# Score products of an attention kernel in 64-row tiles of the TensorE array, issued in turn with the products for the row maxima

## The chip, the cores and the metric

The kernel runs on one core of one Trainium2 chip. The metric is the device time of one execution in microseconds (us). A core has a matrix engine (PE; its weight loads are listed apart as PEld), a vector engine (DVE), a scalar engine (ACT), a general engine (POOL) and a queue that issues transfers (SP). Each runs its own instructions in order and waits on semaphores for the others.

## What is computed

One block of a "macaron" layer on x of 8 sequences x 512 tokens x 128 channels, in float32:

```python
x = x + 0.5 * ffn(layernorm(x))      # 8 experts, the top 2 of a gate weighted
x = x + attn(layernorm(x))
x = x + 0.5 * ffn(layernorm(x))

# attn: 16 heads of 8 channels
q, k = rotary(q), rotary(k)
scores = einsum('bhqd,bhkd->bhqk', q, k) / sqrt(8)
attn = softmax(where(causal, scores, -inf))
out = einsum('bhqk,bhkd->bhqd', attn, v)
```

The change lies in the attention alone, and there in how q·k is multiplied and loaded.

## The kernel before

Three stages follow each other: the first feed-forward layer for all sequences (which also makes q, k and v), the attention, the second feed-forward layer. The attention goes over 8 sequences, and in each over 4 **slots** t = 0 to 3 of 4 heads (HG = 4). A slot has 10 banks k = 0 to 9 of 512 columns each, five for every pair of heads.

q and k are held as three bf16 parts each (PARTS = 3), whose products are summed by the contraction: all nine pairs of parts times 8 channels make 72 rows (ROWS), stacked in `qst` and `kst` on the partitions. Rows 96 to 98 (MAX_ROW) hold the three bf16 parts of a query's row maximum in `qst` and -1 in `kst`; all other rows to 128 are padding. SP's `load_stack` brings the rows of one slot from memory with 8 transfers, `load_max` the maxima with one.

Each block of scores is multiplied twice, once for the maxima and once, transposed, for the weights:

- **S** products (`s_bank`, line 439) use rows 0 to 95 and put scores with queries on the partitions into one of three banks (`sm`, banks 2, 3 and 7, in the turn S_USES). DVE's `maxima` (line 942) adds the mask and takes each row's maximum: one custom instruction per product, with an accumulator read behind it, 16 per slot.
- **ST** products (`st_bank`, line 459) use all 128 rows and put scores minus the maximum, with keys on the partitions, into one of two banks (`st`, banks 0 and 1). ACT's `exponential` (line 689) takes each bank into `prob`; POOL's `select` zeroes what is above the diagonal.

S runs 22 banks (LEAD) ahead of ST, that is two slots and two banks. PE's order is written out in `slot`: at every k the ST bank `here` and behind it the S bank `ahead`; after k = 3, 5, 7 and 9 the products with the values (`weighted`, line 473: float32, four heads in four 32-column strips of the array), at k = 1 or 3 four transposes (`to_tokens`, line 483), at k = 3 the transpose of the maxima (`max_transpose`, line 448), and once per sequence, in slot 1, `to_channels` (line 312) and `output` (line 493). DVE's own `slot` has the ten banks of maxima, after k = 1 `normalised` (lines 951 and 953), and once per sequence `add_output` (line 962).

The waits are: ST for the transferred maxima at k = 0 and for ACT to have taken the bank two before (`st_taken`); S for the stacked rows at k = 0 and for DVE to have taken the bank that used its buffer last (`s_taken`).

Of the kernel before, what the change touches and what calls it, by code (L numbers as in the profile page):

```python
# [28 lines left out]
BF16 = mybir.dt.bfloat16  # L29
# [14 lines left out]
PARTS = 3  # L44
ROWS = PARTS * PARTS * DH
MAX_ROW = 96
HG = 4
# [8 lines left out]
def build(nc, x_in, w_q, w_qs, w_k, w_ks, w_v, w_o, w_gate, b_gate, w1_in, b1_in, w2_in, b2_in,  # L56
          cos_in, sin_in, mask_in, ident_in, pad_in, b2_rows_in, out):
    ctx = ExitStack()
    with ctx:
        def sb(name, shape, dt=F32):  # L60
            return ctx.enter_context(nc.sbuf_tensor(name, shape, dt))
# [40 lines left out]
        v_win = sb("v_win", [P, 2, C, H, VW])  # L102
        qst = [sb(f"qst{i}", [P, H, T], BF16) for i in range(2)]
        kst = [sb(f"kst{i}", [P, H, T], BF16) for i in range(2)]
        prob = [sb(f"prob{i}", [P, BANKS * T]) for i in range(2)]
# [72 lines left out]
        MAX_STEP = LEAD // BANKS - 1  # L178
        STACK = 16 * 8
        PART_STORES = 16 * 2 * PARTS  # L180
# [19 lines left out]
        def exists(half, par, t, k=0):  # L200

            return not isinstance(half, int) or 0 <= 2 * half + par < B

        def prob_at(pair, head, key_tile):
# [8 lines left out]
        def _(sp):  # L213
# [18 lines left out]
            for n, stacks in enumerate((qst, kst)):  # L232
                for buf in stacks:
                    sp.dma_start(buf[ROWS:P, :, :].rearrange("r h t -> r (h t)").bitcast(U32), pad_in[n]).then_inc(pad_rows, 16)

# [12 lines left out]
            def load_stack(b, par, t):  # L248
                heads = slice(HG * t, HG * t + HG)

                def rows(n, a0, a1, r):
                    src = parts_d[b, n, a0:a1, :, heads, :] if isinstance(b, int) else \
                        parts_d[bass.ds(b, 1), n, a0:a1, :, heads, :].rearrange("o a d h t -> (o a) d h t")
                    dst = (qst, kst)[n][par][r * DH:(r + a1 - a0) * DH, heads, :]
                    sp.dma_start(dst.rearrange("r h t -> r (h t)"),
                                 src.rearrange("a d h t -> (a d) (h t)")).then_inc(stacked[par][t], 16)
                for c in range(PARTS):
                    rows(1, 0, PARTS, c * PARTS)
                    rows(0, c, PARTS, c * PARTS)
                    if c:  # L260
                        rows(0, 0, c, c * PARTS + PARTS - c)

            def load_max(half, par, t):

                sp.wait_ge(max_sb, STEPS * (2 * half + par) + t + 1)
                sp.dma_start(qst[par][MAX_ROW:MAX_ROW + PARTS, HG * t:HG * t + HG, :].rearrange("r h (c t) -> r (h c) t", c=C),
                             max_t[:]).then_inc(max_in[par][t], 16)


            store_parts(0, B - 4)  # L270
            sp.wait_ge(pad_rows, 16 * 4)
            for b in range(2):
# [34 lines left out]
        def _(pe):  # L307
# [121 lines left out]

            def s_bank(half, par, t, k):  # L430

                if k == 0:
                    pe.wait_ge(stacked[par][t], (half + 1) * STACK)
                n = SEQ_BANKS * (2 * half + par) + BANKS * t + k
                pe.wait_ge(s_taken, n + 1 + S_FREE - S_SINCE[k])
                pair, kk = divmod(k, 5)
                for hh, i, col in S_BANKS[kk]:
                    h, width = HG * t + 2 * pair + hh, (i + 1) * P
                    last = nc.tensor.matmul(sm[S_USES[k]][:, col:col + width], qst[par][0:MAX_ROW, h, i * P:(i + 1) * P],  # L439
                                            kst[par][0:MAX_ROW, h, 0:width], start=True, stop=True)  # L440
                last.then_inc(s_psum, 1)

            def max_transpose(half, par, t):
# [5 lines left out]
                                    max_parts[:, t % 2].rearrange("p a n -> p (a n)"), ident_bf[:]).then_inc(max_psum, 1)  # L449

            def st_bank(half, par, t, k):

                if k == 0:
                    pe.wait_ge(max_in[par][t], (half + 1) * MAX_LOADS)
                pe.wait_ge(st_taken, SEQ_BANKS * (2 * half + par) + BANKS * t + k + 1)
                pair, kk = divmod(k, 5)
                for hh, j, col, width in ST_BANKS[kk]:
                    h = HG * t + 2 * pair + hh
                    last = nc.tensor.matmul(st[k % 2][:, col:col + width], kst[par][:, h, j * P:(j + 1) * P],  # L459
                                            qst[par][:, h, j * P:T], start=True, stop=True)  # L460
                last.then_inc(st_psum, 1)

# [34 lines left out]
            def slot(half, par, t, beside=None):  # L497
# [4 lines left out]
                for k in range(BANKS):  # L502
                    if exists(*here):
                        st_bank(*here, k)
                    ahead = scores_ahead(half, par, t, k)
                    if exists(*ahead):
                        s_bank(*ahead)
# [668 lines left out]
def pad_rows():  # L1176

    rows = np.zeros((2, P - ROWS, H * T // 2), np.uint32)
    rows[1, MAX_ROW - ROWS:MAX_ROW - ROWS + PARTS] = 0xBF80BF80
    return rows  # L1180
# [33 lines left out]
```

## Time and profile before

| | before |
|---|---|
| median of 3 runs (lowest, highest) | 608.09 us (604.85, 608.38) |
| the profiled execution's own time | 608.06 us |
| its span | 606.3 us |
| busy: PE, DVE, ACT, POOL | 564.7, 508.4, 366.3, 243.0 us |
| moved by transfers | 36.33 MB |

The span is what the profiler saw of the program; the profiled execution's own time has 1.8 us more around it. The first feed-forward stage takes about the first 172 us, the attention runs from there to a little past 470 us, the second feed-forward stage fills the rest. A busy PE is not a PE at its peak, since the records of pipelined matmuls overlap; what a product costs the path is read in the chain of waits.

### The profile page before, as it was taken

To read this page: it belongs to the slowest core of one execution; us is meant where nothing else is said; L and a number is where in the kernel's file an instruction comes from. 1 tells how busy PE (TensorE), PEld (TensorE's weight loads), DVE (VectorE), ACT (ScalarE), POOL (GpSimd) and SP (SyncE) were. 2 spreads that over 40 slices of the span, in tenths; PEclk is the share of its full clock that TensorE was granted. 3 is DMA by queue.
4 is the path that set the end of the run, shared out by engine and by line. 5 is a ranking of instruction groups with operands and counts; after the bars stand their busy time and mean duration, and the time that the engine had idled before them with its cause. 6 is when DMAs were issued, how large, how long until landed. Compare 5 with 4: busy or idle time off the path is not lost.

```text
span 606.3 us, 15242 instructions
## 1 busy us (share of the span) xinstructions
PE 564.7 (93%) x4144; PEld 356.2 (59%) x4144; DVE 508.4 (84%) x2219; ACT 366.3 (60%) x708; POOL 243.0 (40%) x495
## 2 busy tenths in 40 slices
PE   1999999999966999999999999999988899999997
PEld 1877887788842334434443443444433398888886
DVE  4798889888888999898989989898992278888886
ACT  3555656565522777676767767677666655555552
POOL 2126554665456445444444544444452311111110
PEclk9999999999977899999999999999999999999999
DMA  8941011174381223322331333232000000000001
GB/s 241 208 91 29 25 52 52 44 122 94 91 145 46 62 59 78 81 68 55 81 79 45 76 80 65 55 80 41 2 2 4 1 1 19 18 17 17 17 19 35
DMA packets 26902, 36.33 MB, mean 60 GB/s; under 512 B 6536, under 2 KB 20872, under 8 KB 26632
## 3 DMA queue, kind: packets, MB, share of 16 engines
q1 hardware_dynamic: 24488, 34.70, 24.8%
q10 hardware_dynamic: 2368, 1.12, 0.7%
q8 instruction: 17, 0.28, 0.2%
q14 instruction: 29, 0.24, 0.2%
HBM read 27.01 MB, written 8.39 MB: 58 GB/s over the span
## 4 chain that ended last, share of the span: by engine, by line
PE 64%; DVE 21%; issue 8%; ACT 5%; DVEq 1%; POOL 1%; DMA 1%; ACTq 0%; POOLq 0%
PE bank L347 14%; PE bank L473 9%; PE bank L459 9%; PE bank L439 9%; DVE bank L942 7%; PE bank L333 5%; PE bank L335 4%; PE bank L334 4%; PE bank L312 3%; ACT prob L689 3%; DVE row_max L942 2%; PE bank L483 2%; DVE acc L861 2%; DVE x L861 1%; PE bank L493 1%
## 5 line engine op out<-in xcount | busy, mean ns | idle before, releaser
L942 DVE CUSTOM_DVE_ANT_0 bank<-bank,mask 128x512 f32<-128x512 f32 (+3 forms) x512 | 237.5, 518 | 21.9 <-PE bank L439 20.0
L689 ACT ACTIVATE prob<-bank 128x512 f32<-128x512 f32 x320 | 178.0, 597 | 81.1 <-PE bank L459 76.7
L1093 POOL TENSOR_SCALAR_AFFINE_SELECT prob<-prob 128x256 f32<-128x256 f32 x256 | 99.9, 408 | 143.0 <-ACT prob L689 142.0
L439 PE MATMUL bank<-kst,qst 96*128 96x512 bf16 (+3 forms) x512 | 125.8, 309 | 11.5 <-DVE row_max L942 6.0
L861 DVE SCALAR_TENSOR_TENSOR acc<-bank,weight,acc 128x128 f32<-128x128 f32 x384 | 111.4, 343 | 23.1 <-PE bank L347 20.8
L459 PE MATMUL bank<-qst,kst 128*128 128x512 bf16 (+3 forms) x512 | 124.8, 306 | 5.3 <-ACT prob L689 4.8
L347 PEld LDWEIGHTS bank<-w,hidden 128*128 128x128 f32 x768 | 98.9, 192 | 10.5 <-issue 2.2
L613 ACT ACTIVATE hidden<-bank,b 128x512 f32<-128x512 f32 x96 | 65.9, 691 | 63.9 <-PE bank L335 63.0
L347 PE MATMUL bank<-w,hidden 128*128 128x128 f32 x768 | 103.6, 279 | 0.4 <-DVE acc L861 0.4
L473 PE MATMUL bank<-prob,v_win 128*9 128x512 f32 (+3 forms) x1024 | 93.2, 438 | 0.1
L459 PEld LDWEIGHTS bank<-qst,kst 128*128 128x128 bf16 x512 | 40.7, 98 | 85.0 <-ACT prob L689 58.3
L439 PEld LDWEIGHTS bank<-kst,qst 96*128 96x128 bf16 x512 | 45.5, 100 | 48.5 <-DVE row_max L942 20.9
L942 DVE DVE_READ_ACCUMULATOR2_ANT row_max<- 128x1 f32 x512 | 71.6, 140 | 0.1
L333 PE MATMUL bank<-xt_f_hi,w_lo 128*128 128x512 f32 x128 | 59.9, 468 | 3.5 <-DVE b L906 1.8
L334 PE MATMUL bank<-xt_f_hi,w_hi 128*128 128x512 f32 x128 | 51.3, 400 | 0.0
L335 PE MATMUL bank<-xt_f_lo,w_hi 128*128 128x512 f32 x128 | 51.2, 400 | 0.0
L1019 POOL TENSOR_TENSOR ln_f_rstd<-ln_f_var,minus_half 128x4 f32<-128x4 f32 x16 | 16.6, 1039 | 65.9 <-DVE ln_f_var L772 65.9
L1026 POOL TENSOR_TENSOR xt_f_lo<-xt_f,xt_f_hi 128x512 fp32r<-128x512 f32 x16 | 20.5, 1283 | 49.3 <-ACT xt_f_hi L584 49.3
L347 PEld LDWEIGHTS bank<-w,prob 128*128 128x128 f32 x256 | 32.5, 191 | 7.7 <-DVE acc L861 6.0
L347 PE MATMUL bank<-w,prob 128*128 128x128 f32 x256 | 34.8, 279 | 1.2 <-DVE acc L861 1.0
L473 PEld LDWEIGHTS bank<-prob,v_win 128*9 128x9 f32 x1024 | 15.6, 88 | 30.4 <-issue 27.8
L577 ACT ACTIVATE ln_f_xn<-x,ln_f_shift,ln_f_rstd 128x128 f32 (+1 forms) x64 | 26.3, 482 | 9.2 <-DVE ln_f_shift L781 9.2
(101 smaller groups left out, 697.7 us busy)
## 6 DMA issues: line engine op xcount, KB each, us to landing
kst<-qk_parts_dram SPq DMA_DIRECT2D x96, 96.0 KB
qk_parts_dram<-qk_parts SPq DMA_DIRECT2D x48, 128.0 KB, 2.3
qst<-qk_parts_dram SPq DMA_DIRECT2D x64, 64.0 KB
qst<-qk_parts_dram SPq DMA_DIRECT2D x32, 96.0 KB
qst<-qk_parts_dram SPq DMA_DIRECT2D x64, 32.0 KB
out<-x SPq DMA_DIRECT2D x8, 256.0 KB, 2.3
qst<-in_pad SPq DMA_DIRECT2D x2, 896.0 KB
kst<-in_pad SPq DMA_DIRECT2D x2, 896.0 KB
```

The lines of the kernel that those rows point to most:

```text
L333: nc.tensor.matmul(dst, w("lo"), xt("hi"), start=True, stop=False)
L334: nc.tensor.matmul(dst, w("hi"), xt("hi"), start=False, stop=False)
L335: return nc.tensor.matmul(dst, w("hi"), xt("lo"), start=False, stop=True)
L347: last = nc.tensor.matmul(pb[e % 2][:, c * P:(c + 1) * P], hidden[e % len(hidden)][:, c * P:(c + 1) * P], w2[:, e, :], start=True, stop=True)
L439: last = nc.tensor.matmul(sm[S_USES[k]][:, col:col + width], qst[par][0:MAX_ROW, h, i * P:(i + 1) * P], kst[par][0:MAX_ROW, h, 0:width], s ...
L459: last = nc.tensor.matmul(st[k % 2][:, col:col + width], kst[par][:, h, j * P:(j + 1) * P], qst[par][:, h, j * P:T], start=True, stop=True)
L473: last = nc.tensor.matmul(pv[32 * hh:32 * hh + VW, j * P:T], v_win[:, par, j, HG * t + hh, :], prob[t % 2][:, at:at + width], start=(j == ...
L613: nc.scalar.activation(hidden[e % len(hidden)], pa[e % 2][:, :], ACT.Relu, bias=b1[:, e:e + 1]).then_inc(ffn[f]["h"], 1)
L689: nc.scalar.activation(prob[t % 2][:, k * T:(k + 1) * T], st[k % 2][:, :], ACT.Exp, scale=SCALE).then_inc(st_taken, 1)
L861: last = nc.vector.scalar_tensor_tensor(out=acc[:, c, :] if e < E - 1 else here, in0=pb[e % 2][:, c * P:(c + 1) * P], scalar=weight[:, par ...
L942: last = nc.vector.tensor_tensor_reduce(out=scores, in0=scores, in1=mask[:, T - width:T], scale=1.0, scalar=NEG, op0=ALU.add, op1=ALU.max, ...
L1093: nc.gpsimd.affine_select(out=out, in_=out, compare_op=ALU.is_ge, fill=0.0, base=0, pattern=pattern, channel_multiplier=-1).then_inc(causa ...
```

## The change

- `TERMS` lists six of the nine pairs of parts: 48 rows (ROWS) instead of 72. The three smallest are no longer computed: middle by smallest, smallest by middle and smallest by smallest. MAX_ROW becomes 61, the maxima stand in rows 61 to 63, so that one slot's stack fills 64 rows (TILE).
- `qst` and `kst` hold half the columns: slots 0 and 1 lie on partitions 0 to 63, slots 2 and 3 on partitions 64 to 127 (`row_tile`, `slots`). S products use 61 rows and ST products 64, each in a 64-row tile of the array, the upper or the lower.
- `load_stack` issues 7 transfers (STACK) instead of 8, with 384 KB instead of 576 KB a slot. The padding is loaded by 8 transfers of 16 rows x 8 KB instead of 4 of 56 rows x 16 KB.
- `both_banks` issues the products of an ST bank and an S bank one by one in turn, where `slot` had issued first the one bank and then the other. A bank has one or two products. The waits are the same, but S's wait now stands ahead of the second ST product.

What S runs ahead by is unchanged: at k = 0 to 7 the S product is of slot t + 2 and so in the other tile; at k = 8 and 9 it is of slot t + 3, which is the same tile as ST's for t = 1 and 3: 4 bank pairs of 40.

```diff
-ROWS = PARTS * PARTS * DH
-MAX_ROW = 96
+TERMS = ((0, 0), (0, 1), (0, 2), (1, 0), (1, 1), (2, 0))
+ROWS = len(TERMS) * DH
+TILE = 64
+MAX_ROW = TILE - PARTS
...
-        qst = [sb(f"qst{i}", [P, H, T], BF16) for i in range(2)]
-        kst = [sb(f"kst{i}", [P, H, T], BF16) for i in range(2)]
+        qst = [sb(f"qst{i}", [P, H // 2, T], BF16) for i in range(2)]
+        kst = [sb(f"kst{i}", [P, H // 2, T], BF16) for i in range(2)]
...
-                for c in range(PARTS):
-                    rows(1, 0, PARTS, c * PARTS)
-                    rows(0, c, PARTS, c * PARTS)
-                    if c:
-                        rows(0, 0, c, c * PARTS + PARTS - c)
+                for a0, a1, r in ((0, 3, 0), (0, 2, 3), (0, 1, 5)):
+                    rows(1, a0, a1, r)
+                for a0, a1, r in ((0, 1, 0), (0, 1, 1), (0, 2, 2), (1, 3, 4)):
+                    rows(0, a0, a1, r)
...
+            def both_banks(here, ahead, k):
+
+                here_products, ahead_products = st_products(*here, k), s_products(*ahead)
+                st_waits(*here, k)
+                st_last = next(here_products)
+                s_waits(*ahead)
+                s_last = next(ahead_products)
+                st_more, s_more = next(here_products, None), next(ahead_products, None)
+                (st_more or st_last).then_inc(st_psum, 1)
+                (s_more or s_last).then_inc(s_psum, 1)
...
-                    if exists(*here):
-                        st_bank(*here, k)
                     ahead = scores_ahead(half, par, t, k)
-                    if exists(*ahead):
+                    if exists(*here) and exists(*ahead):
+                        both_banks(here, ahead, k)
+                    elif exists(*here):
+                        st_bank(*here, k)
+                    elif exists(*ahead):
                         s_bank(*ahead)
```

On PE, these are banks k = 2 and 3 of slot 1 of the first sequence before the change (output, then operands, then the shape; S is line 439 there, ST line 459, and the waits stand in brackets):

```order
L459 MATMUL bank<-qst,kst 128x384 [waits st_taken]
L459 MATMUL bank<-qst,kst 128x128
L439 MATMUL bank<-kst,qst 128x256 [waits s_taken]
L439 MATMUL bank<-kst,qst 128x256
L459 MATMUL bank<-qst,kst 128x384 [waits st_taken]
L459 MATMUL bank<-qst,kst 128x128
L439 MATMUL bank<-kst,qst 128x512 [waits s_taken]
L448 MATMUL bank<-ident_bf,max_parts 48x128 [waits max_split,max_sb]
L473 MATMUL bank<-prob,v_win 9x512 [waits v_copied,pv_taken,causal]
L473 MATMUL bank<-prob,v_win 9x512 x3
```

The same place on PE after the change (S is line 449 there, ST line 457):

```order
L457 MATMUL bank<-qst,kst 128x384 [waits st_taken]
L449 MATMUL bank<-kst,qst 128x256 [waits s_taken]
L457 MATMUL bank<-qst,kst 128x128
L449 MATMUL bank<-kst,qst 128x256
L457 MATMUL bank<-qst,kst 128x384 [waits st_taken]
L449 MATMUL bank<-kst,qst 128x512 [waits s_taken]
L457 MATMUL bank<-qst,kst 128x128
L501 MATMUL bank<-ident_bf,max_parts 48x128 [waits max_split,max_sb]
L514 MATMUL bank<-prob,v_win 9x512 [waits v_copied,pv_taken,causal]
L514 MATMUL bank<-prob,v_win 9x512 x3
```

The products are the same in number and shape; the second ST product of a bank has moved behind the first S product and behind its wait for DVE, and everything after the pair stands as it stood.

## Rows read from the trace of the kernel before

**Rows 1.** Busy time of each engine in a stretch of the attention

```profile
core 0: us, PE busy (x) PEld busy (x) DVE busy (x) ACT busy (x) POOL busy (x), PEclk, DMA share, GB/s
310.00:350.00 40.00, 39.42 (x327) 17.01 (x325) 36.59 (x155) 27.59 (x55) 18.07 (x54) 1.00 0.25 61
```

**Rows 2.** Timeline of ACT: `take_weighted` ending slots, first and last of 21

```profile
247.09 0.59 ACT L701 COPY xt_a<-bank 128x512 f32<-128x512 f32 x1
...
423.56 0.59 ACT L701 COPY xt_a<-bank 128x512 f32<-128x512 f32 x1
```

**Rows 3.** Chain of waits, 280 to 320 us: start us, us, what

```profile
300.53 0.46 PE bank L483 x4
...
301.91 0.17 PE bank L448
302.08 0.98 PE bank L473 x8
303.05 0.33 PE bank L459 x2
303.38 0.22 PE bank L439 x2
...
304.03 0.76 PE bank L473 x8
...
313.54 0.59 PE bank L312 x4
...
315.00 0.55 PE bank L473 x8
...
316.09 1.06 PE bank L493 x8
...
317.59 0.38 PE bank L473 x8
```

**Rows 4.** Timeline of DVE without gaps: start us, us, instruction

```profile
286.04 0.46 DVE L942 CUSTOM_DVE_ANT_0 bank<-bank,mask 128x256 f32<-128x256 f32 x1
...
286.43 0.73 DVE L942 CUSTOM_DVE_ANT_0 bank<-bank,mask 128x512 f32<-128x512 f32 x1
...
287.07 0.33 DVE L942 CUSTOM_DVE_ANT_0 bank<-bank,mask 128x128 f32<-128x128 f32 x1
...
287.32 0.59 DVE L942 CUSTOM_DVE_ANT_0 bank<-bank,mask 128x384 f32<-128x384 f32 x1
...
287.84 0.73 DVE L942 CUSTOM_DVE_ANT_0 bank<-bank,mask 128x512 f32<-128x512 f32 x1
...
293.31 0.25 DVE L951 RECIPROCAL o_rcp<-bank 128x16 f32<-128x16 f32 x1
...
293.81 0.42 DVE L942 CUSTOM_DVE_ANT_0 bank<-bank,mask 128x256 f32<-128x256 f32 x1
...
318.51 0.68 DVE L962 TENSOR_TENSOR x<-bank,x 128x512 f32<-128x512 f32 x1
```

**Rows 5.** Waits, 230 to 390 us: engine line waited for, us, times, longest

```profile
PEld bank L459 <- ACT prob L689: 32.3, 59, 0.9
...
DVE bank L942 <- PE bank L439: 10.3, 24, 0.7
```

**Rows 6.** Chain of waits in the first feed-forward stage

```profile
155.29 0.89 PE bank L347 x8
```

**Rows 7.** Windows at the ends of the attention, columns as in rows 1

```profile
189.00:190.00 1.00, 0.39 (x2) 0.11 (x2) 1.00 (x7) 0.52 (x1) 1.00 (x1) 1.00 0.02 5
190.00:191.00 1.00, 0.66 (x3) 0.21 (x3) 1.00 (x6) 0.62 (x1) 1.00 (x2) 0.94 0.04 8
...
200.00:201.00 1.00, 1.00 (x3) 0.26 (x2) 0.85 (x5) 0.89 (x3) 0.41 (x1) 0.50 0.00 0
201.00:202.00 1.00, 0.87 (x7) 0.49 (x6) 1.00 (x6) 0.74 (x3) 0.00 (x0) 0.94 0.06 12
```

**Rows 8.** Chain of waits at the lower clock, 197 to 199 us

```profile
197.47 0.43 PE bank L439 x2
```

More of the change, by code:

```diff
@@ L178, in build @@
         MAX_STEP = LEAD // BANKS - 1
-        STACK = 16 * 8
+        STACK = 16 * 7
         PART_STORES = 16 * 2 * PARTS
@@ L202, in exists, with row_tile, slots @@
             return not isinstance(half, int) or 0 <= 2 * half + par < B
+        def row_tile(t):
+            return TILE * (t // 2)
+        def slots(t):
+            return slice(HG * (t % 2), HG * (t % 2) + HG)
         def prob_at(pair, head, key_tile):
@@ L233, in _ @@
                 for buf in stacks:
-                    sp.dma_start(buf[ROWS:P, :, :].rearrange("r h t -> r (h t)").bitcast(U32), pad_in[n]).then_inc(pad_rows, 16)
+                    for r in (0, TILE):
+                        sp.dma_start(buf[r + ROWS:r + TILE, :, :].rearrange("r h t -> r (h t)").bitcast(U32),
+                                     pad_in[n]).then_inc(pad_rows, 16)
             def store_parts(first, end):
@@ L428, in _, with s_products, st_products, s_waits @@
             st, sm, pv, t0, t1 = bank[0:2], (bank[2], bank[3], bank[7]), bank[4], bank[5], bank[6]
-            def s_bank(half, par, t, k):
+            def s_products(half, par, t, k):
+                pair, kk = divmod(k, 5)
+                for hh, i, col in S_BANKS[kk]:
+                    h, width = HG * (t % 2) + 2 * pair + hh, (i + 1) * P
+                    rows = slice(row_tile(t), row_tile(t) + MAX_ROW)
+                    yield nc.tensor.matmul(sm[S_USES[k]][:, col:col + width], qst[par][rows, h, i * P:(i + 1) * P],
+                                           kst[par][rows, h, 0:width], start=True, stop=True)
+            def st_products(half, par, t, k):
+                pair, kk = divmod(k, 5)
+                for hh, j, col, width in ST_BANKS[kk]:
+                    h, rows = HG * (t % 2) + 2 * pair + hh, slice(row_tile(t), row_tile(t) + TILE)
+                    yield nc.tensor.matmul(st[k % 2][:, col:col + width], kst[par][rows, h, j * P:(j + 1) * P],
+                                           qst[par][rows, h, j * P:T], start=True, stop=True)
+            def s_waits(half, par, t, k):
                 if k == 0:
@@ L435, in s_bank, with st_waits, st_bank @@
                 pe.wait_ge(s_taken, n + 1 + S_FREE - S_SINCE[k])
[L436 to L440, printed above, removed]
-                last.then_inc(s_psum, 1)
+            def st_waits(half, par, t, k):
+                if k == 0:
+                    pe.wait_ge(max_in[par][t], (half + 1) * MAX_LOADS)
+                pe.wait_ge(st_taken, SEQ_BANKS * (2 * half + par) + BANKS * t + k + 1)
+            def s_bank(*at):
+                s_waits(*at)
+                for last in s_products(*at):
+                    pass
+                last.then_inc(s_psum, 1)
+            def st_bank(*at):
+                st_waits(*at)
+                for last in st_products(*at):
+                    pass
+                last.then_inc(st_psum, 1)
+            def both_banks(here, ahead, k):
[7 more added lines that the diff above has]
+                (s_more or s_last).then_inc(s_psum, 1)
             def max_transpose(half, par, t):
@@ L449, in max_transpose @@
                                     max_parts[:, t % 2].rearrange("p a n -> p (a n)"), ident_bf[:]).then_inc(max_psum, 1)
[L451 to L461, printed above, removed]
             def weighted(half, par, t, j):
@@ L502, in slot @@
                 for k in range(BANKS):
-                    if exists(*here):
+                    ahead = scores_ahead(half, par, t, k)
+                    if exists(*here) and exists(*ahead):
+                        both_banks(here, ahead, k)
+                    elif exists(*here):
                         st_bank(*here, k)
-                    ahead = scores_ahead(half, par, t, k)
-                    if exists(*ahead):
+                    elif exists(*ahead):
                         s_bank(*ahead)
@@ L1176, in pad_rows @@
 def pad_rows():
-    rows = np.zeros((2, P - ROWS, H * T // 2), np.uint32)
+    rows = np.zeros((2, TILE - ROWS, H // 2 * T // 2), np.uint32)
     rows[1, MAX_ROW - ROWS:MAX_ROW - ROWS + PARTS] = 0xBF80BF80
```

8 lines of the change are left out of this document (5 added, 3 removed).

## Prediction

> **What bounds the kernel now.** The change touches the attention alone, so I first read the windows of a steady stretch of it. PE is busy 39.42 of 40 us, DVE 36.59, ACT 27.59, and the granted clock is 1.00, the 2.4 GHz level [rows 1]. PE and DVE are both nearly full, so the question is which of them sets the pace and how far behind the other is. The pace is in ACT's timeline: `take_weighted` ends every slot once, and 21 of them lie between 247.09 and 423.56 us [rows 2], so 20 slots take 176.47 us, 8.82 us each.
>
> Next, PE's work in one slot, priced by what each piece adds to the chain of waits [rows 3]. A bank of 512 columns costs 0.22 us, and a slot has 20 (10 S, 10 ST): 4.40. The bank behind a `weighted` block costs 0.33, so changing to the full array costs 0.11, four times a slot: 0.44. The four `weighted` blocks cost 0.98 + 0.76 + 0.55 + 0.38 = 2.67, the transposes to tokens 0.46, that of the maxima 0.17, and `to_channels` and `output`, once in four slots, (0.59 + 1.06) / 4 = 0.41. The sum is 8.55 of 8.82 us: PE sets the pace.
>
> Then DVE's work, from start to start in stretches without a gap [rows 4]: 0.39 us for a product of 256 columns (286.04 to 286.43), 0.64 for 512, 0.25 for 128, 0.52 for 384. Each form occurs four times a slot: 4 x 1.80 = 7.20. `normalised` takes 0.50 (293.31 to 293.81), `add_output` 0.68 once in four slots, 0.17. The sum is 7.87 us. So DVE stands 0.95 us a slot below the pace, and that is all that a faster PE can give. In the waits of 230 to 390 us (160 us, 18 slots), DVE waits 10.3 us for S products, 0.57 a slot, and PE's weight loads wait 32.3 us for ACT [rows 5]; part of that is in the order of the slot and not in PE's load.
>
> **What the change removes.** An S and an ST bank of different tiles can be multiplied at once. The trace of before has no two row tiles, but it has four column tiles: `weighted` at j = 0 is four float32 products of 512 columns in 0.98 us [rows 3], while four float32 products of 128 columns on the whole array take 0.89 [rows 6], so that four of 512 would take 3.56. Tiles thus run beside each other here at 3.6 of an ideal 4. I take a pair of banks at 0.22 us, the price of one; the bounds are 0.22 (nearest to the row of the column tiles) and 0.44 (no overlap at all). The fewer rows alone, 61 and 64 for 96 and 128, give PE nothing: S with 96 rows and ST with 128 cost the same 0.22.
>
> **What it adds.** The tokens' transposes, those of the maxima, `to_channels` and `output` used the same full array as S and ST did; now they lie between 64-row products. That is about three more changes of form per slot beside the four that `weighted` makes already. At 0.11 us each (0.33 against 0.22) [rows 3], they cost 0.33.
>
> The Trainium skill ("TensorEngine Tiling (Array Packing)", Key Properties) speaks against the change here: changing the tiling mode drains the engine, though changing only the tile does not. The row agrees on the first half with its 0.11 us; no run before has two row tiles, so the second half stands on the column tiles alone. By the rule and by the row the sum is the same, since the seven changes below carry that price.
>
> PE's slot afterwards: ten pairs 2.20; the one bank pair a slot (4 of 40) that shares a tile 0.22 more; seven changes 0.77; and 2.67 + 0.46 + 0.17 + 0.41 = 3.71 as before. That is 6.90 us against DVE's 7.87. **DVE becomes the bound**, and overlap of a bit over half would be enough for it (8.88 without overlap, less 1.01 of the 1.98 that the nine pairs could save).
>
> As for the new order, the second ST product now stands behind S's wait for DVE, and behind it on PE stand all later products and ACT's exponential of that bank. Six of ten ST banks have two products. ACT is then late by part of a DVE bank, 0.64 to 0.78 us, but it is busy 27.59 of 40 us [rows 1], 6.1 us a slot, and can follow DVE's pace of 7.87. S has three buffers: when DVE frees one, two filled ones, some 1.4 us of work, lie ahead of it, and the longest thing that PE does between pairs is the maxima's transpose with the first `weighted`, 0.17 + 0.98, then a pair at 0.33: 1.48. That is just about covered. If DVE is late, PE waits for it, and overlap is lost just where PE has time.
>
> The transfers fall by 192 KB a slot and one issue on SP; no wait for them stands in the chain, so I count this at nothing, and the smaller padding too (its cover is the first feed-forward stage). The maxima's transfer keeps its place, but a shorter slot leaves it less time before ST's k = 0; if it came late, PE would wait there.
>
> **The sum.** The bounds of a slot are 7.87 (DVE without a gap) and 8.82 (nothing gained). I take 8.05: DVE's floor and a third of today's 0.57 wait, since what stays is only what the order of the slot causes. Slots that hold both kinds of banks are 29 full ones (22 banks of lead leave out the last two, and one at the end is mixed with the feed-forward layer's statistics). 29 x (8.82 - 8.05) = 22.3 us. At the first slot the clock stands at 0.50 until 201.1 us [rows 7] and a bank costs 0.43 [rows 8], so hiding S gives perhaps 1 us there. In all 23.3 off the profiled execution's 608.06 us, which is the median of the runs (608.09) to 0.03: **585 us**. At DVE's floor it would be 608 - 27.6 - 1 = 579.
>
> The Trainium skill ("TensorE: Matmul & The Clock Gate", Measured speedup vs the span model) sets packed tiles at one product's time and some 4 ns for each further tile; by it the pair would stay at 0.22 us, the sum is the same, and no run before shows it for row tiles.
>
> **Rivals.**
>
> 1. *Half the gain.* The waits tie the engines: ST waits for ACT, S for DVE, and the second ST product waits for both, so DVE keeps most of its wait. For it: today's 32.3 us of waits for ACT [rows 5]. Against it: ACT has 1.7 us to spare a slot and S three buffers. With the slot half way, at 8.43: 29 x 0.39 = 11 us, 597 us.
> 2. *No overlap.* The tiles alternate without running at once, because an S product is released only when the ST product has gone through, or because the array takes them in turn. Then PE's slot is 8.55 + 0.33 = 8.88 and still sets the pace: 29 x 0.33 = 10 us more, 618 us. It decides from an overlap under half. Against it: the column tiles [rows 3, 6].
> 3. *The clock.* PE now has gaps. With PE busy 0.39 and 0.66 of the last two microseconds, the clock fell to its 1.2 GHz level at 190.9 us and came back at 201.1 after PE had been busy without a pause [rows 7], 10 us. At that level a bank costs 0.43 [rows 8], about twice, and a slot near 13.5 (about twice 6.90). One such fall a sequence (32 us) would lose 10 x (1 - 8.05 / 13.5) = 4.0 us against a gain of 4 x 0.77 = 3.1: about 614 us; from three falls in four sequences the change costs time. Against it: PE would still be at work 6.90 of 8.05 us, 86%, far more than ahead of that fall.
>
> **Chances and range.** Forecast 0.68 (its own range 578 to 592), half the gain 0.14, no overlap 0.08, the clock 0.10, of which half with falls rarer than that, which ends near 608. A measurement of this kernel tells about 1% from no change, 6 us. So faster by over 1% has 0.82, within 1% 0.05, slower 0.13. The range takes in DVE's floor with 3 us below it for the first slots, and rival 1: 576 to 603, which leaves out the rest, just under 0.2.
>
> **What will show it.** Pairs of S and ST starting within a few hundredths of a microsecond of each other, and a pair adding 0.22 us to the chain, show the overlap; 0.44 shows rival 2. DVE busy over 97% in the steady windows and PE waiting for `row_max` show that the bound has moved; slots of 8.05 us show the sum. If the clock in the windows of the attention is under 1.00, it is rival 3. If DVE still waits 0.5 us a slot for S at full clock, it is rival 1. What would make the prediction wrong altogether is a cost of 64-row products that no row here has: a slower weight load, or the bank's write, when both tiles send results at once.

## The result, and the profile after

The changed kernel took **601.28 us** (median of 5 runs, 600.42 to 606.54) against 607.68 for the kernel before beside it (5 runs, 604.85 to 608.38): ratio 0.9916, interval 0.9895 to 0.9938. Later, with 6 runs on another chip, it was 604.08 (600.21 to 605.63) beside 607.43, ratio 0.9942 [0.9916, 0.9968]. So 3.4 to 6.4 us were gained (607.43 less 604.08, 607.68 less 601.28), about 1% or less, where 23.3 were forecast.

The profiled execution of the changed kernel is the longest of its five (606.54 us, span 604.8). A second profile of the same kernel, below, took 601.37 (span 599.6). I read the steady slots in the first, since they agree, and the ends in both.

The page's first part, after:

```profile
PE 549.5 (91%) x4144; PEld 329.0 (54%) x4144; DVE 504.4 (83%) x2219; ACT 366.6 (61%) x708; POOL 242.9 (40%) x495
```

PE lost 15.2 us of busy time (564.7 before), the others nearly nothing. Windows of the steady stretch, columns as in [rows 1], a short one and one of 160 us:

```profile
310.00:350.00 40.00, 37.10 (x342) 14.10 (x338) 36.10 (x156) 28.52 (x57) 17.80 (x54) 1.00 0.18 50
230.00:390.00 160.00, 147.30 (x1336) 53.98 (x1334) 147.94 (x634) 114.76 (x228) 75.20 (x229) 1.00 0.17 47
```

PE no longer fills the stretch (39.42 of 40 in [rows 1], 37.10 now), but DVE isn't fuller either (36.59, now 36.10). ACT's timeline, `take_weighted`, as in [rows 2]:

```profile
246.67 0.59 ACT L744 COPY xt_a<-bank 128x512 f32<-128x512 f32 x1
255.43 0.58 ACT L744 COPY xt_a<-bank 128x512 f32<-128x512 f32 x1
263.47 0.59 ACT L744 COPY xt_a<-bank 128x512 f32<-128x512 f32 x1
271.49 0.58 ACT L744 COPY xt_a<-bank 128x512 f32<-128x512 f32 x1
281.09 0.59 ACT L744 COPY xt_a<-bank 128x512 f32<-128x512 f32 x1
...
419.08 0.59 ACT L744 COPY xt_a<-bank 128x512 f32<-128x512 f32 x1
```

Twenty slots take 172.41 us: **8.62 us a slot** for 8.82. The slots differ. The four intervals shown end slots 2, 3, 0 and 1 of a sequence: 8.76, 8.04, 8.02, 9.60 us. Before, the same four took 8.86, 8.35, 8.34, 9.78. The two ordinary slots gained 0.3 us each, the one with `add_output` (2) 0.1, the one with `to_channels` and `output` (1) 0.2.

The waits of 230 to 390 us, as in [rows 5]:

```profile
ACT prob L732 <- PE bank L457: 42.6, 65, 1.4
PEld bank L457 <- ACT prob L732: 41.6, 106, 0.9
...
PEld bank L449 <- DVE row_max L985: 13.2, 41, 0.6
...
DVE bank L985 <- PE bank L449: 9.3, 21, 1.0
```

PE's weight loads wait more for ACT (32.3, now 41.6) and for DVE, and DVE still waits for S: 10.3 before, 9.3 now, in 18.6 slots 0.50 us each. Most of what PE gained it spends waiting, and its partners go hardly faster. DVE is idle for 12.06 of these 160 us (160 less 147.94), and 9.3 of them are its wait for S.

Do the products overlap? PE's timeline in slot 1 (line 457 is ST, 449 S, 514 `weighted`, 325 `to_channels`, 534 `output`):

```profile
311.60 0.39 PE L457 MATMUL bank<-qst,kst 64*128 64x512 bf16 x1
311.61 0.39 PE L449 MATMUL bank<-kst,qst 61*128 61x128 bf16 x2
311.83 0.32 PE L457 MATMUL bank<-qst,kst 64*128 64x384 bf16 x1
...
312.95 0.38 PE L449 MATMUL bank<-kst,qst 61*128 61x512 bf16 x1
...
313.64 1.16 PE L534 MATMUL bank<-w_o,ln_a_xn 128*128 128x128 f32 x8 [0.26 <-ACT ln_a_xn L748]
...
314.85 0.22 PE L449 MATMUL bank<-kst,qst 61*128 61x128 bf16 x1
```

They do: an ST and an S product start 0.01 us apart, and the next pair 0.23 us after the first. Behind it stands what wasn't foreseen: `output` waits 0.26 us for ACT's copy, lasts 1.16 us, and no S product starts between 312.95 and 314.85. DVE's timeline of the same stretch:

```profile
312.22 0.30 DVE L985 CUSTOM_DVE_ANT_0 bank<-bank,mask 128x128 f32<-128x128 f32 x1 [0.38 <-PE bank L449]
...
313.72 0.14 DVE L985 DVE_READ_ACCUMULATOR2_ANT row_max<- 128x1 f32 x1
313.72 0.73 DVE L985 CUSTOM_DVE_ANT_0 bank<-bank,mask 128x512 f32<-128x512 f32 x1
314.37 0.14 DVE L985 DVE_READ_ACCUMULATOR2_ANT row_max<- 128x1 f32 x1
315.54 0.30 DVE L985 CUSTOM_DVE_ANT_0 bank<-bank,mask 128x128 f32<-128x128 f32 x1 [1.03 <-PE bank L449]
```

DVE had emptied all three buffers and stood for 1.03 us (0.38 behind the second `weighted` and `to_channels`). The chain of waits in an ordinary slot shows the same at k = 3, as in [rows 3]:

```profile
300.31 0.22 PE bank L501
...
300.57 1.04 PE bank L514 x8
301.62 0.16 PE bank L457
301.78 0.21 PE bank L449
302.04 0.13 issue
302.16 0.23 DVE bank L985
```

The maxima's transpose (L501) and the first `weighted` hold PE from 300.31 to 301.6; the chain then goes through an S product to a DVE that has been waiting for it, 0.33 us in its timeline:

```profile
302.16 0.30 DVE L985 CUSTOM_DVE_ANT_0 bank<-bank,mask 128x128 f32<-128x128 f32 x1 [0.33 <-PE bank L449]
```

Last the ends of the attention, where at first only S runs and at last only ST. Windows, first of the kernel before (other windows than those of [rows 7]), then after:

```profile
204.00:208.00 4.00, 3.91 (x30) 1.41 (x32) 3.85 (x19) 2.77 (x6) 2.82 (x9) 1.00 0.03 6
...
460.00:470.00 10.00, 8.09 (x69) 3.51 (x65) 2.23 (x10) 7.54 (x18) 3.57 (x12) 1.00 0.01 4
```

```profile
200.00:204.00 4.00, 3.52 (x19) 0.90 (x16) 3.71 (x17) 2.98 (x6) 1.55 (x5) 0.50 0.03 7
204.00:208.00 4.00, 3.96 (x23) 0.94 (x22) 3.17 (x14) 1.88 (x4) 2.80 (x9) 0.50 0.01 2
208.00:212.00 4.00, 3.83 (x35) 1.02 (x30) 3.46 (x15) 2.83 (x6) 0.82 (x2) 0.92 0.18 48
...
460.00:470.00 10.00, 8.86 (x59) 2.65 (x59) 0.55 (x2) 6.42 (x14) 3.55 (x11) 0.83 0.01 1
```

The granted clock stays at its 1.2 GHz level longer: it came back at 201.1 us before and at 208.6 now (0.92 in the mean of 208 to 212). What PE did ahead of that differs as well. Before, its last pause ended at 196.87 us (0.68 us, waiting for ACT); now it had pauses of 0.03 to 0.25 us, among them waits for ACT and DVE, up to 205.06. So in both kernels the clock rose behind a stretch in which PE had no pause, and that stretch came later.

Split at three points of ACT's timeline, the change from before to this profiled execution is +0.6 us up to the end of slot 1 of the first sequence, the first that `take_weighted` ends (212.00 to 212.60), -6.0 in the next 27 slots and +3.8 in the tail up to the last copy; to the second profile it is -1.3, -6.2 and +0.8.

### The profile page after: what moved, and what is told of

It reads as the page before. It is cut to its first block, busy times and chain, and to the rows that moved or that the text cites. A ratio compares the mean times of both kernels' runs of the same rounds, so it can differ in the third digit from the quotient of the medians.

```text
span 604.8 us, 15182 instructions
## 1 busy us (share of the span) xinstructions
PE 549.5 (91%) x4144; PEld 329.0 (54%) x4144; DVE 504.4 (83%) x2219; ACT 366.6 (61%) x708; POOL 242.9 (40%) x495
## 2 busy tenths in 40 slices
DMA packets 24958, 27.42 MB, mean 45 GB/s; under 512 B 6224, under 2 KB 20560, under 8 KB 24784
## 3 DMA queue, kind: packets, MB, share of 16 engines
HBM read 18.10 MB, written 8.39 MB: 44 GB/s over the span
## 4 chain that ended last, share of the span: by engine, by line
PE 52%; DVE 29%; issue 10%; ACT 6%; POOL 1%; DMA 1%; DVEq 1%; SPq 0%; ACTq 0%; POOLq 0%
PE bank L360 14%; DVE bank L985 13%; PE bank L514 6%; PE bank L346 5%; PE bank L457 5%; PE bank L348 5%; PE bank L347 5%; DVE row_max L985 4%; PE bank L449 3%; ACT prob L732 3%; PE bank L325 3%; DVE acc L904 2%; PE bank L524 2%; DVE x L904 1%; PE bank L534 1%
## 5 line engine op out<-in xcount | busy, mean ns | idle before, releaser
L985 DVE CUSTOM_DVE_ANT_0 bank<-bank,mask 128x512 f32<-128x512 f32 (+3 forms) x512 | 234.8, 523 | 20.4 <-PE bank L449 19.5
L732 ACT ACTIVATE prob<-bank 128x512 f32<-128x512 f32 x320 | 182.3, 600 | 84.7 <-PE bank L457 77.2
L449 PE MATMUL bank<-kst,qst 61*128 61x512 bf16 (+3 forms) x512 | 125.5, 319 | 15.5 <-DVE row_max L985 10.3
L457 PE MATMUL bank<-qst,kst 64*128 64x512 bf16 (+3 forms) x512 | 124.9, 313 | 8.9 <-ACT prob L732 7.9
L904 DVE SCALAR_TENSOR_TENSOR acc<-bank,weight,acc 128x128 f32<-128x128 f32 x384 | 111.4, 344 | 23.1 <-PE bank L360 20.8
L457 PEld LDWEIGHTS bank<-qst,kst 64*128 64x128 bf16 x512 | 40.9, 95 | 108.5 <-ACT prob L732 74.7
L514 PE MATMUL bank<-prob,v_win 128*9 128x512 f32 (+3 forms) x1024 | 96.8, 453 | 1.1
L449 PEld LDWEIGHTS bank<-kst,qst 61*128 61x128 bf16 x512 | 34.4, 96 | 37.0 <-DVE row_max L985 31.4
L1083 POOL TENSOR_TENSOR prob<-prob 128x512 f32<-128x512 f32 x16 | 20.5, 1280 | 29.1 <-DVE prob L879 29.1
```

Source lines behind the costliest of these rows:

```text
L449: yield nc.tensor.matmul(sm[S_USES[k]][:, col:col + width], qst[par][rows, h, i * P:(i + 1) * P], kst[par][rows, h, 0:width], start=True, ...
L457: yield nc.tensor.matmul(st[k % 2][:, col:col + width], kst[par][rows, h, j * P:(j + 1) * P], qst[par][rows, h, j * P:T], start=True, stop ...
L514: last = nc.tensor.matmul(pv[32 * hh:32 * hh + VW, j * P:T], v_win[:, par, j, HG * t + hh, :], prob[t % 2][:, at:at + width], start=(j == ...
L732: nc.scalar.activation(prob[t % 2][:, k * T:(k + 1) * T], st[k % 2][:, :], ACT.Exp, scale=SCALE).then_inc(st_taken, 1)
L904: last = nc.vector.scalar_tensor_tensor(out=acc[:, c, :] if e < E - 1 else here, in0=pb[e % 2][:, c * P:(c + 1) * P], scalar=weight[:, par ...
L985: last = nc.vector.tensor_tensor_reduce(out=scores, in0=scores, in1=mask[:, T - width:T], scale=1.0, scalar=NEG, op0=ALU.add, op1=ALU.max, ...
```

## The experiments

Times are medians beside the kernel before on the same chip; single runs say so. "Slot" is the mean of the same 20 steady slots. Three theories are weighed: PE's blocks outlast what lies ready for DVE and ACT, so that the engines wait for each other in turn (hand-over); the new order puts products in each other's way (order); the clock at the ends takes the gain (clock). The expectations split the first of them: 'blocks' where the long blocks make DVE wait, 'ACT's turn' where PE and ACT wait for each other over ST's two buffers.

**The changed kernel again.** No edit.

> The changed kernel once more, for a second profile. Its profiled execution took 606.54 us, while the other four took 600.4 to 601.6. If the clock in the tail of the attention is what sets it apart, this one takes 600 to 602 us, has a granted clock of 1.00 between 460 and 480 us (0.83 before), and the same slots of 8.62 us in the steady stretch (the mean of 20 slots between 246.67 and 419.08 us). If the 606 us are of the steady stretch, the slots are shorter here than 8.62.

601.37 us (one run), slot 8.61. The steady slots repeat to 0.01 us; the ends are what scatters.

**Bank by bank**, in 64-row tiles but in the old order:

```diff
-                        both_banks(here, ahead, k)
+                        st_bank(*here, k)
+                        s_bank(*ahead)
```

> The 64-row tiles stay; the products go bank by bank again, ST's one or two and then S's. Theory 'order': the second ST product behind S's wait makes ACT late, so without it the time falls to 595 to 599 us. Theory 'overlap': the turn of products is what lets them run at once; bank by bank 4 of 10 pairs lose part of it, 0.1 to 0.2 us each, some 0.6 us a slot on PE, and the time rises to 602 to 607 us if PE's load still matters. Theory 'blocks' (DVE waits because PE's long blocks between pairs outlast S's buffers): within 2 us of 601.

603.16 us, 0.9935 [0.9918, 0.9952], slot 8.55. A little better than alternation in the slots and no better in the whole. Two products of one bank ahead of the other bank's cost nothing in the slots, so alternation one by one isn't what brings the overlap.

**No tiles**: the kernel before with `both_banks`' order alone.

> The kernel before with only the order changed: products of an ST and an S bank in turn on the whole array, 72 rows of parts, 8 transfers a slot. Theory 'order': the new order costs time by itself, 612 to 618 us. Theories 'overlap' and 'blocks': PE has the same work in the same time, 606 to 610 us, and all of the gain of the change comes from the tiles.

610.74 us, 1.0062 [1.0045, 1.0079], slot 8.98, between the two forecasts. The new order alone costs 0.16 us a slot; with it in place, the tiles, with their fewer rows and transfers, give 0.36 (8.98 to 8.62).

**S first**: in `both_banks` the S product and its wait ahead of the ST product.

```diff
-                st_waits(*here, k)
-                st_last = next(here_products)
                 s_waits(*ahead)
                 s_last = next(ahead_products)
+                st_waits(*here, k)
+                st_last = next(here_products)
```

> The changed kernel with S's wait and product ahead of ST's in each pair. Theory 'ACT ahead of S' (S products queue behind ST's wait for ACT, 41.6 us of waits in 160): DVE gets its banks earlier and the time falls to 590 to 596 us, with DVE's wait for S near nothing. Theory 'blocks': what DVE waits for is the long blocks, whose place is unchanged, so within 2 us of 601. It could also rise to 603 to 608 us, if ST behind S's wait makes ACT the late one.

604.65 us, 0.996 [0.9945, 0.9975], slot 8.64. Its waits:

```profile
PEld bank L449 <- DVE row_max L985: 45.5, 95, 0.9
...
DVE bank L985 <- PE bank L449: 9.4, 19, 0.9
```

PE's wait only changes its name: 45.5 us for DVE in place of 41.6 for ACT. DVE's own wait, 9.4, doesn't move. That is against the order as the main cause. The time is that of the third forecast; 'blocks' had put it within 2 us of 601.

**A short first `weighted`** (128 of 512 columns at j = 0):

```diff
+                    if j == 0:
+                        width = P
...
-   nc.tensor.matmul(pv[32 * hh:32 * hh + VW, j * P:T], ...
+   nc.tensor.matmul(pv[32 * hh:32 * hh + VW, j * P:j * P + width], ...
```

> The changed kernel with the first products with the values (j = 0) on 128 columns instead of 512: they leave out the other columns' share of the sum, and the block shrinks from 1.04 us to some 0.3. Theory 'blocks': the transpose of the maxima and this block together outlast S's buffers, so DVE's wait behind it (0.33 us an ordinary slot) goes, ordinary slots fall from 8.03 to 7.7 us and the mean of 20 steady slots from 8.62 to 8.3 or less. Theory 'ACT's turn' (ST's two buffers and the end of a slot at ACT set the pace): the slots stay at 8.5 to 8.6, since PE then only waits longer for ACT.

597.67 us (one run), slot 8.41. The ordinary slots fall from 8.03 to 7.89 and 7.76, near their DVE sum of 7.70 (7.20 and 0.50), and DVE's wait from 9.3 to 7.3 us. The mean lies between the two forecasts.

**A short `output`** (one of four column blocks):

```diff
-                for c in range(C):
+                for c in range(1):
```

> The changed kernel with one of four products of the output projection per sequence; three quarters of the projected tokens are left out. The block in slot 1 shrinks from 1.16 us to 0.3. Theory 'blocks': slot 1 of a sequence falls from 9.6 us to 8.7 or less, the mean of 20 slots from 8.62 to 8.4, the whole by 6 to 8 us. Theory 'ACT's turn': slot 1 is long because ACT's copy of the channels stands between two exponentials, and the slot stays above 9.3.

599.67 us (one run), slot 8.45. Slot 1 falls from 9.60 to 8.93, which is also between the forecasts. DVE's wait for S becomes shorter, its longest 0.4 us in place of 1.0:

```profile
DVE bank L985 <- PE bank L449: 5.8, 20, 0.4
```

With the run before: each of the two blocks costs about 0.2 us a slot by the mean.

**Half of DVE's work** (maxima over half the columns):

```diff
-                    scores = sm[S_USES[k]][:, col:col + width]
+                    scores = sm[S_USES[k]][:, col:col + width // 2]
```

> The changed kernel with DVE's maxima over half of each product's columns; the other half of the keys is left out of the maximum. DVE's work in a slot falls by some 2.2 us, from 7.87 to 5.7. Theory 'DVE is the bound' (the prediction's): slots fall by as much until the next engine binds, to 7.0 or less. Theory 'ACT's turn': ACT and PE's waits for it set the pace, slots stay above 8.2. Theory 'blocks': S's buffers are filled again at once, but each block still stands in PE's order, so slots go to about PE's and ACT's own sum, 7.2 to 7.8.

591.54 us (one run), slot 8.21. Windows and waits:

```profile
230.00:390.00 160.00, 150.40 (x1407) 57.32 (x1403) 110.76 (x666) 119.08 (x239) 77.50 (x236) 1.00 0.18 50
```

```profile
PEld bank L457 <- ACT prob L732: 51.4, 129, 0.9
DVE bank L985 <- PE bank L449: 44.0, 73, 1.6
```

DVE's load falls by 37 us in 160, the slot by only 0.41 of 8.62. So DVE bounds part of the slot, not all of it. The 7.2 to 7.8 us of 'blocks' were missed; 8.21 is what 'ACT's turn' had forecast, and slot 1 didn't fall, but stayed near 9.6 us.

**Half of ACT's exponential**:

> The changed kernel with ACT's exponentials over half of each bank; the other half keeps old values. An exponential takes some 0.35 us instead of 0.54 from start to start, ACT's work in a slot falls from 6.3 to 4.3 us. Theory 'ACT's turn': PE's waits for ACT (41.6 us in 160) fall by more than half and slots go to 8.1 or less. Theory 'blocks': within 0.1 of 8.62, DVE's wait for S unchanged at some 0.5 us a slot.

594.52 us (one run), slot 8.39. ACT, busy 115 of 160 us, was never a bound by its load, and yet a shorter exponential gives 0.23 us a slot: PE's waits for a free ST bank fall from 41.6 to 29.5 us. Both forecasts miss: the waits fall by less than half, and the slot by more than 0.1. Four cuts, two on PE, one on DVE and one on ACT, thus give 0.17 to 0.41 each. If one engine were the bound, only the cuts on that engine would have told.

**Blocks apart, all work kept.** The first `weighted` goes in two column halves at k = 3 and 4, the maxima's transpose behind the first half, `output` in halves at k = 8 and 9, and ACT's copy for it one exponential earlier:

```diff
-                    if k in (3, 5, 7, 9) and exists(*behind):
+                    if k in (3, 4) and exists(*behind):
+                        weighted(*behind, 0, (k - 3) * 2 * P, (k - 2) * 2 * P)
+                    if k == MAX_AT and exists(*newest):
+                        max_transpose(*newest)
+                    if k in (5, 7, 9) and exists(*behind):
                         weighted(*behind, k // 2 - 1)
...
-                        elif k == 8:
-                            output(*out_of[:2])
+                        elif k in (8, 9):
+                            output(*out_of[:2], (k - 8) * 2, (k - 7) * 2)
...
-                    if k == 7 and t == 1 and exists(*out_of):
+                    if k == 6 and t == 1 and exists(*out_of):
```

> The changed kernel with PE's long blocks taken apart, nothing left out: the first products with the values in two halves of columns behind k = 3 and k = 4, the maxima's transpose behind the first half, the output projection in two halves at k = 8 and 9, and ACT's copy of the channels one bank earlier. Theory 'blocks': what the short block and the short projection gave (0.21 and 0.17 us a slot), mostly: steady slots 8.3 to 8.4, time 592 to 596 us. Theory 'ACT and PE take turns' (their work adds up, since ST has only two buffers): the work is the same, so 8.5 to 8.6 and 599 to 602 us.

**598.9 us**, 0.9861 [0.9841, 0.9881], slot 8.36: 8.99, 7.92, 7.83, 8.58 for slots 2, 3, 0 and 1. Slot 1 alone gives a full microsecond, the ordinary slots 0.1 to 0.2, and slot 2 loses 0.2. The slot is as 'blocks' had it; the time is above its 592 to 596. Windows and waits:

```profile
230.00:390.00 160.00, 150.61 (x1532) 55.95 (x1531) 152.64 (x656) 121.65 (x236) 77.56 (x236) 1.00 0.18 49
```

```profile
PEld bank L457 <- ACT prob L736: 26.2, 77, 0.7
...
PEld bank L449 <- DVE row_max L989: 15.0, 28, 0.9
...
DVE bank L989 <- PE bank L449: 3.8, 10, 0.6
```

DVE's wait for S falls from 9.3 to 3.8 us and PE's for ACT from 41.6 to 26.2. That shows the hand-over by a change that leaves no work out, and it's the fastest full kernel here. What each of the three moves gave isn't separated. Again, beside the unedited changed kernel on one chip:

> Blocks taken apart, on the same chip. If the 0.26 us a steady slot (29 slots, 7.5 us) all arrive in the total: 593 to 595 us. If the ends of the attention, at the lower clock, take part of it back as on the first chip: 597 to 599 us.

> The changed kernel, timed beside the one with blocks taken apart: 600 to 602 us, ratio to the kernel before 0.990 to 0.993.

598.09 us (597.31 to 598.51), 0.9848 [0.983, 0.9866], beside 604.08, 0.9942 [0.9916, 0.9968]. It beats both kernels; 6.0 of the 7.5 us that its slots save arrive in the total.

**What bounds it then.** The same with half of DVE's work, and with half of the exponential:

> Blocks taken apart, and DVE's maxima over half of each product's columns (the other half of the keys is left out of the maximum). Theory 'DVE is the bound once the blocks are apart': steady slots fall from 8.36 to 7.7 us or less (half maxima alone went from 8.62 to 8.21). Theory 'ACT and PE take turns': 8.0 or more, with PE still waiting 25 us or more for ACT in 160.

> Blocks taken apart, and ACT's exponentials over half of each bank (the other half keeps old values). Theory 'ACT and PE take turns': slots fall from 8.36 to 8.1 us or less. Theory 'DVE is the bound once the blocks are apart': 8.25 or more, and PE waits for DVE where it waited for ACT.

583.79 and 599.74 us (one run each; the second has a slower tail), slots 7.94 and 8.26. With the blocks apart, cutting DVE still gives 0.42, cutting ACT only 0.10 (0.23 before the split). In the first of them PE is busy for nearly all of the time:

```profile
230.00:390.00 160.00, 155.84 (x1616) 60.28 (x1618) 117.53 (x690) 125.99 (x248) 81.67 (x248) 1.00 0.19 52
```

Its weight loads still wait 36.9 us for ACT there, so a full PE isn't shown to be the bound. Neither theory gets both runs: 7.94 lies between the two forecasts, and at 8.26, where DVE was to be the bound, PE still waits 31.9 us for ACT. DVE matters more than ACT then; what sets the rest stays open.

**The clock at the ends.** Filler products of the full array (float32, 128 rows) where only S or only ST runs, in the changed kernel and in the one before, then with the split and the banks in the old order:

```diff
                 s_bank(0, 0, t, k)
+                filler(bank[0])
```

> The changed kernel with filler products on PE (two float32 products of 128 columns per bank, into a bank that nobody reads) where only S runs before the first slot and where only ST runs in the last slots. Theory 'clock': with 64-row products PE is so lightly loaded there that the clock stays at its lower level longer (0.58 to 0.66 in the mean of 172 to 212 us, 0.74 before; 0.74 to 0.91 at 450 to 470), and that takes back 3 to 5 us of the gain: the clock goes to 0.9 or more in both stretches and the time falls to 594 to 598 us. Without that theory: 601 us or more, the filler being extra work. The steady slots stay at 8.62.

> The kernel before with the same filler. It is the other half of a pair: the kernel before also loses clock at the start (0.74). Theory 'clock': it gains there too, but less than the changed kernel, 603 to 606 us, and the difference to the changed kernel with filler is the gain of the steady slots alone, 29 x 0.20 = 6 us or some 8 us. If the filler costs as much as it gives, 607 us or more.

> All that looked good together: 64-row tiles, products bank by bank (8.55 us a slot in the steady stretch against 8.62), blocks taken apart, filler for the clock. If the three add up: steady slots 8.25 to 8.35, time 588 to 593 us. If blocks and order are the same gain counted twice: 8.35 to 8.5, 593 to 597 us.

616.97 (1.017 [1.0128, 1.0211]), 609.49 (1.0048 [1.0031, 1.0066]) and 612.8 us (1.0082 [1.0053, 1.011]), steady slots 8.62, 8.82 and 8.34. In the kernel before, the filler raises the clock early, in the changed one late. Windows of the changed kernel with filler, then of the one before:

```profile
176.00:180.00 4.00, 4.00 (x14) 2.29 (x15) 2.45 (x11) 0.00 (x0) 0.00 (x0) 0.50 0.45 125
```

```profile
176.00:180.00 4.00, 4.00 (x35) 3.88 (x35) 3.69 (x17) 1.56 (x3) 1.27 (x1) 1.00 0.87 216
```

PE counts as full in both, but at 1.00 in one and 0.50 in the other, and there it gets through 14 products in place of 35. The two timelines also price a change of form, here at full clock, changed kernel first:

```profile
196.15 0.39 PE L449 MATMUL bank<-kst,qst 61*128 61x512 bf16 x1
196.47 0.71 PE L498 MATMUL bank<-ident 128*128 128x128 f32 x4
197.11 0.39 PE L449 MATMUL bank<-kst,qst 61*128 61x128 bf16 x2
```

```profile
182.64 0.38 PE L439 MATMUL bank<-kst,qst 96*128 96x128 bf16 x2
182.86 0.61 PE L445 MATMUL bank<-ident 128*128 128x128 f32 x4
183.31 0.38 PE L439 MATMUL bank<-kst,qst 96*128 96x512 bf16 x1
```

An S bank and its filler take 0.96 us (196.15 to 197.11) with two changes of form, and 0.67 (182.64 to 183.31) with none: about 0.15 us a change. With the filler, its changes of form and a clock that is still low, slot 1 of the first sequence of the changed kernel ends at 220.25 us for 212.60. In the kernel before it ends at 208.99 for 212.00, so there the filler at the start gains 3.0 us; the tail then takes 38.02 us for 33.83. Filler at the start alone wasn't run.

Filler that stays in the 64-row tile, without and with the split:

> The changed kernel with filler that stays in the 64-row tiles: where only S or only ST runs, at both ends of the attention, each bank's products are issued once more into a bank that nobody reads. No change of form, 0.22 us a bank at the full clock. Theory 'clock': the clock of 172 to 212 us goes from 0.58 to 0.66 up to 0.85 or more, slot 1 of the first sequence ends at 209.5 us or before (210.7 and 212.6 without), and the time falls to 596 to 599 us. Theory 'the clock sees little of 64-row products' (the last filler kept PE busy 4.00 of 4.00 us for 14 us without the clock rising): the clock stays under 0.75, time 601 to 604 us.

> The kernel with blocks taken apart (598.9 us, steady slots 8.36) and the same filler. If the clock is worth 2 to 4 us: 595 to 597 us. If not: 599 to 601 us.

608.16 (1.0007 [0.9981, 1.0032]) and 600.99 (0.991 [0.9875, 0.9944]), no better than without. Windows of the first:

```profile
176.00:180.00 4.00, 4.00 (x16) 2.49 (x16) 3.39 (x15) 1.07 (x2) 1.26 (x1) 0.50 0.50 137
180.00:184.00 4.00, 4.00 (x16) 2.66 (x15) 1.73 (x8) 0.59 (x1) 0.00 (x0) 0.50 0.00 0
```

PE without a pause, and the clock still at 1.2 GHz. The kernel before without filler also stands at 0.50 in these two windows, with PE busy 3.70 and 4.00 of 4.00 us; what sets the rows apart is the kernel before with filler, which has 1.00 in the first of them. No filler tried here repays its price in the whole.

## Why the prediction was wrong

The direction was right and 601.28 lies inside the range (the later 604.08 just outside), but the gain was 15 to 27% of the forecast one. By the prediction's own steps:

**The overlap** (a pair at 0.22 us) was right: pairs start 0.01 us apart and follow at 0.23. Rival 2 falls, and against the kernel without tiles they are worth 0.36 us a slot. The Trainium skill ("TensorEngine Tiling (Array Packing)", Key Properties) says that different tiles can load weights and multiply in parallel; the 0.01 us agrees.

**A change of form** was mis-sized: about 0.15 us, not 0.11, which had been read from `weighted`'s 32-column tiles. Seven changes at that price make 0.28 us more, PE's slot 7.2 in place of 6.90; that is an estimate, since four of the seven are `weighted`'s own. By the prediction's sum this alone costs nothing, since 7.2 is still under DVE's 7.87.

**The slot of 8.05, "DVE's floor and a third of today's 0.57 wait", is the step that failed.** The slot took 8.62. In DVE's terms that is 147.94 / 160 x 8.62 = 7.97 us of work in place of 7.87, 0.50 of waiting for S in place of 0.18, and 0.15 of other idle time (12.06 less 9.3 us of 160) that the sum had at nothing. The step fails in three ways.

1. DVE's wait for S is not a remainder of a slow PE. It was 0.57 us a slot and is 0.50 with a PE that has time to spare. It comes where one block on PE outlasts the filled S buffers, and these blocks didn't get shorter. The sentence "That is just about covered" compared 1.48 us of block with 1.4 of work lying ready, and that block wasn't the longest: by the prediction's own rows the second `weighted` and `to_channels`, both behind k = 5, with the pair that follows are 0.76 + 0.59 + 0.33 = 1.68. The rows show the cover missing: 0.33 us of idle DVE behind the transpose and the first `weighted`, 0.38 and 1.03 behind `to_channels` and `output`, which the step hadn't weighed. Taking the blocks apart gave 0.26 us a slot and cut the wait to 3.8 us of 160, 0.20 a slot. That is 0.26 of the 0.57 us by which the slot missed 8.05.
2. The mean over four slots hid that they differ. DVE's sum is 7.70 in an ordinary slot and 8.38 with `add_output`; PE's, with seven changes at 0.15, is by estimate about 8.4 in slot 1 (7.2 less the mean share 0.41, plus 0.59 + 1.06). The larger of the two, slot by slot, has a mean of (8.38 + 8.4 + 2 x 7.70) / 4 = 8.05 with no wait at all, so the forecast slot left no room for one. The floor of 7.87 could only be had if slack moved freely from slot to slot. That two ST and three S buffers don't let it is argued; no run has more of them.
3. DVE's own work, 7.97 us a slot, is 0.1 above the sum from rows without a gap. There the accumulator read of 0.14 us runs beside the next product (both start at 313.72 above); ahead of a wait it stands alone (314.37). The same reckoning was open before: 36.59 of 40 us in [rows 1] is 8.07 us of a slot of 8.82, more than the slot that was forecast, and the long window of the kernel before, 147.33 of 160, gives 8.12:

```profile
230.00:390.00 160.00, 156.84 (x1307) 68.45 (x1305) 147.33 (x619) 112.72 (x224) 73.81 (x224) 1.00 0.29 69
```

So rival 1, "the waits tie the engines", came nearest: its sign, 0.5 us a slot of DVE waiting for S at full clock, is what the rows show, and even its slot of 8.43 was too good for 8.62. Its reason holds in part: the place of the second ST product, which it named, is worth some 0.07 us a slot, and PE's long blocks, which it didn't name, more.

**The order**, counted free because ACT "can follow DVE's pace", costs 0.16 us a slot without tiles and some 0.07 with them (8.62 against 8.55 bank by bank). It's a small part of the miss.

**The transfers** at nothing: no wait for one stands in the steady waits of the changed kernel; they moved 27.42 MB in place of 36.33.

**The first slots**, forecast at 1 us gained, and **rival 3, the clock**: in the steady windows it stayed at 1.00, so the rival as it was put falls. A lower clock does cost time at the ends, which it didn't speak of. In 204 to 208 us the three profiles with full-array S and ST products (before, before with the new order, before with filler) have 1.00; the changed kernel in its three profiles has 0.50, 0.78 and 0.58. The kernel without tiles has the new order and the clock of before, so the delay comes with the tiles and not with the order. How the tiles bring it about is shown only in part. Without filler, PE's pauses could account for it: they last until 205.06 us, among them waits for ACT and DVE, where they had ended at 196.87 before. They can't account for the low clock with filler, since PE then had no pause in 176 to 184 us and the clock still stood at 0.50. Why stays open. The two profiles of one kernel differ by 5 us at the same steady slots, and all of it lies at the ends: -1.3 and +0.8 in one, +0.6 and +3.8 in the other.

Against the 23.3 us forecast, the 27 slots between the two ends gave 6.2 of 27 x 0.77 = 20.8; that is the miss of 14.6 us. The rest is the ends.

## What to carry to other kernels

When an engine that is nearly full gets faster, look at what its partner does during its longest uninterrupted block, per slot and not by the mean: if the buffers between them hold less than that block, the partner's wait stays. Spread such blocks between the pieces that the partner waits for before or together with the speed-up; here that gave another 0.9% (0.9848 beside 0.9942) with no work saved. And take the floor as the mean of each slot's larger sum (here 8.05, by estimate), not the larger of two mean sums (7.87).

## What the runs showed of the hardware

- **The clock and 64-row products.** With filler, PE was busy 4.00 of 4.00 us in 176 to 180 us in three kernels: the granted clock was 1.00 where all its products were full-array ones, 0.50 (1.2 GHz) where full-array filler stood between 64-row products, and 0.50 through eight microseconds where the filler was 64-row products too. The Trainium skill ("TensorE: Matmul & The Clock Gate", Part 1) has the clock follow how busy PE has recently been; these rows do not follow the busy time that the profile shows, and here the measurement decides. Without filler the rows agree with it: in both kernels the clock came back behind a stretch of PE without a pause, which the changed kernel reached later (205.06 us for 196.87).
- **A change between 64-row and full-array products** cost about 0.15 us at full clock, 0.29 for the two in a period of 0.96 against 0.67. The same skill's "TensorEngine Tiling (Array Packing)" (Key Properties) says that a change of tiling mode drains the engine; the rows agree, with that price.
